# Wide rank matmuls for the first 64 chunks, and edge sums added in operations of one node tile each

## What was changed

In part 0 the ranks are computed in four PSUM banks of up to eight source tiles each. One matmul with the triangle covers all source tiles of a bank, and these four are issued before `cum_ready`; 25 matmuls of 64 columns then add the earlier counts, and VectorE waits once a bank. Part 1 keeps two matmuls a source tile. In the arithmetic on ranks that follows, for both parts, conversions are folded into the operations that use them: five operations fewer in a part. `EDGE_ADDS` had 13 places among the 26 record columns of a tile, with one or two node tiles an addition; it now has every place from 1 to 25, 25 by the diff, with one node tile each.

```diff
--- before.py
+++ after.py
@@ -266,10 +266,13 @@
         WEIGHED = range(2, TC, 3)
         BY_ACT = TC - len(WEIGHED)
         STORES = 4
+        PER_BANK = BANK // EARLY
+        RANKS = [range(j, min(T, j + PER_BANK)) for j in range(0, T, PER_BANK)]
+        assert len(RANKS) == 4
         ZERO_AT = 13
         assert T == ZLATE + NREC
         LOADS = ((0, 6), (6, TC))
-        EDGE_ADDS = (2, 4, 5, 7, 8, 10, 12, 14, 15, 17, 19, 21, 23)
+        EDGE_ADDS = tuple(range(1, TC))
         FROM = 3
         ADD = 1
         PIECES = 6 * 2 * 3
@@ -808,10 +811,22 @@
                     mm = pe.matmul(tot, pick[:, T - 1 - j:2 * T - 1 - j], oh_src[:, j, lo:hi], start=(j == 0), stop=(j == T - 1))
                 mm.then_inc(tot_done, 1)
 
+                if q == 0:
+                    for b, js in enumerate(RANKS):
+                        o = acc[:, b * BANK:b * BANK + len(js) * EARLY].rearrange("p (j c) -> p j c", j=len(js))
+                        pe.matmul(o, triB[:, :], oh_src[:, js[0]:js[-1] + 1, lo:hi], start=True, stop=False,
+                                  skip_group_check=True)
+                    pe.wait_ge(cum_ready, 1)
+                    for b, js in enumerate(RANKS):
+                        for i, j in enumerate(js):
+                            at = b * BANK + i * EARLY
+                            mm = pe.matmul(acc[:, at:at + EARLY], spread[:, j, :], cumB[:, lo:hi], start=False,
+                                           stop=(i == len(js) - 1), skip_group_check=True)
+                        mm.then_inc(rank_done, 1)
+                    continue
                 pe.wait_ge(cum_ready, q + 1)
                 for j in range(T):
-                    if q * T + j >= 4:
-                        pe.wait_ge(rank_taken, q * T + j - 3)
+                    pe.wait_ge(rank_taken, q * T + j - 3)
                     o = acc[:, (j % 4) * BANK:(j % 4) * BANK + hi - lo]
                     pe.matmul(o, triB[:, :], oh_src[:, j, lo:hi], start=True, stop=False)
                     pe.matmul(o, spread[:, j, :], cumB[:, lo:hi], start=False, stop=True).then_inc(rank_done, 1)
@@ -1122,27 +1137,29 @@
                 dve.sem_inc(lists_taken, 1)
 
                 for j in range(T):
-                    dve.wait_ge(rank_done, q * T + j + 1)
+                    if q:
+                        dve.wait_ge(rank_done, len(RANKS) + j + 1)
+                        ranks = acc[:, (j % 4) * BANK:(j % 4) * BANK + hi - lo]
+                    else:
+                        b = j // PER_BANK
+                        if j == RANKS[b][0]:
+                            dve.wait_ge(rank_done, b + 1)
+                        ranks = acc[:, b * BANK + (j - RANKS[b][0]) * EARLY:b * BANK + (j - RANKS[b][0] + 1) * EARLY]
                     if j >= 2:
                         dve.wait_ge(rank_taken, q * T + j - 1)
                     dve.copy_predicated(earlier[j % 2][:, at], oh_src[:, j, at].bitcast(mybir.dt.uint16),
-                                        acc[:, (j % 4) * BANK:(j % 4) * BANK + hi - lo]).then_inc(rank_taken, 1)
+                                        ranks).then_inc(rank_taken, 1)
                 dve.wait_ge(rank_taken, (q + 1) * T)
-                link(dve.tensor_tensor(before[:, at], before[:, at], tf[:, S_LO, at], ALU.add))
-
-                link(dve.tensor_copy(ti[:, 2, at], before[:, at]))
+                link(dve.tensor_tensor(ti[:, 2, at], before[:, at], tf[:, S_LO, at], ALU.add))
                 dve.tensor_scalar(listI[:, 0, at], ti[:, 2, at], P - 1, None, ALU.bitwise_and)
                 link(dve.tensor_scalar(listI[:, 1, at], ti[:, 2, at], P, None, ALU.bitwise_and))
-                dve.tensor_copy(tf[:, WR, at], listI[:, 0, at])
-                link(dve.tensor_copy(tf[:, POS, at], listI[:, 1, at]))
-                link(dve.scalar_tensor_tensor(out=tf[:, S_HI, at], in0=tf[:, WR, at], scalar=float(TC),
-                                              in1=tf[:, S_HI, at], op0=ALU.mult, op1=ALU.add))
-                link(dve.tensor_tensor(tf[:, POS, at], tf[:, POS, at], tf[:, D_LO, at], ALU.mult))
-                link(dve.tensor_tensor(tf[:, POS, at], tf[:, POS, at], tf[:, S_HI, at], ALU.add))
+                dve.scalar_tensor_tensor(out=tf[:, S_HI, at], in0=listI[:, 0, at], scalar=float(TC),
+                                         in1=tf[:, S_HI, at], op0=ALU.mult, op1=ALU.add)
+                link(dve.tensor_tensor(tf[:, POS, at], listI[:, 1, at], tf[:, D_LO, at], ALU.mult))
                 if q == 0:
-                    dve.tensor_copy(stage_rows[:, :, REC].bitcast(I32), tf[:, POS, 0:UNIT])
+                    dve.tensor_tensor(stage_rows[:, :, REC].bitcast(I32), tf[:, POS, 0:UNIT], tf[:, S_HI, 0:UNIT], ALU.add)
                     dve.tensor_copy(stage_rows[:, :, DE:REC], metaX[:, 0:UNIT, 0:MX - 1]).then_inc(first_meta, 1)
-                dve.tensor_copy(metaX[:, at, 4].bitcast(I32), tf[:, POS, at]).then_inc(pos_ready, 1)
+                dve.tensor_tensor(metaX[:, at, 4].bitcast(I32), tf[:, POS, at], tf[:, S_HI, at], ALU.add).then_inc(pos_ready, 1)
 
             for q, (lo, hi) in enumerate(PARTS):
                 record_rows(q, lo, hi)
```

## The computation

```python
# edges are sorted by dst; edge_index = (row, col) = (src, dst)
h = relu(layernorm(x))
x = x + relu(segment_sum((h @ W_lin + b_lin)[col] + edge_attr @ W_edge + b_edge, row))
h = relu(layernorm(x))
deg = segment_sum(w, row)                 # w: edge_weight, and 1 for an added loop per node
dinv = where(deg > 0, rsqrt(deg), 0)
def gcn_conv(h, W, b):
    h = h @ W
    msg = (dinv[row] * w * dinv[col])[:, None] * h[col]
    return segment_sum(msg, row) + b
x = x + gcn_conv(relu(gcn_conv(h, W1, b1)), W2, b2)
```

## The kernel as it stood

| What | Value |
|---|---|
| median of three runs (lowest to highest) | 894.07 us (892.79 to 895.2) |
| the profiled execution | 895.0 us, its span 893.0 us |
| busy, of the span | PE 91%, DVE 61%, ACT 53%, POOL 47% |
| the chain that ended last, by line | PE L996 29%, POOL L534 29%, issue 16%, DMA 12% |
| L534, the scatters | x416, 413.0 us busy, 993 ns each |
| L1299, the edge adds | x325, 90.6 us busy, 282 ns each |
| one L1299 of 128x132, start to start of the next operation (241.43 to 241.64) | 0.21 us |
| one L1299 of 128x66, the same (240.25 to 240.39) | 0.14 us |
| DMA share from 16 to 17, 18 to 19, 19 to 20 and 20 to 21 us | 0.92, 0.69, 0.07, 0.00 |
| PE and DVE busy from 200 to 240 us | 39.93 and 38.09 of 40 us |
| PE and DVE busy from 520 to 560 us | 33.80 and 29.34 of 40 us |

### Profiler output for the unedited kernel

One profiled execution on the slowest core, in us unless ns is written; L12 is line 12 of the kernel. 1 busy time (PEld: TensorE's weight loads), 2 busy tenths in 40 slices (PEclk: granted clock), 3 DMA queues, 4 the chain that ended last, 5 costly groups with the idle time before them and its releaser, 6 DMA issues.

```text
span 893.0 us, 19943 instructions
## 1 busy us (share of the span) xinstructions
PE 814.9 (91%) x5447; PEld 612.5 (69%) x5447; DVE 543.4 (61%) x2341; ACT 473.8 (53%) x1903; POOL 418.5 (47%) x433
## 2 busy tenths in 40 slices
PE   5577699999989989998898979999999999999997
PEld 4226488888989879987787878987555556555554
DVE  7979688899989989997887878965000004000002
ACT  1101797789989988997887868972001002000001
POOL 2677777777777777777777777300000000000000
PEclk9855699999999999999989898999999999999999
DMA  7797868776656676665555555457888886878862
GB/s 259 242 303 251 249 189 210 230 213 176 198 173 199 169 206 160 196 219 166 169 172 169 170 165 166 160 215 267 309 312 300 301 308 226 309 292 306 312 238 74
DMA packets 160357, 199.77 MB, mean 224 GB/s; under 512 B 118286, under 2 KB 127421, under 8 KB 153842
## 3 DMA queue, kind: packets, MB, share of 16 engines
q1 hardware_dynamic: 128600, 135.60, 48.7%
q10 hardware_dynamic: 18298, 48.52, 15.0%
q0 software_dynamic: 13344, 14.54, 5.5%
HBM read 118.83 MB, written 78.75 MB: 221 GB/s over the span
## 4 chain that ended last, share of the span: by engine, by line
PE 37%; POOL 29%; issue 16%; DMA 12%; SPq 2%; DVE 2%; ACT 0%; POOLq 0%; DVEq 0%; ACTq 0%
PE acc L996 29%; POOL records L534 29%; DMA records<-stage 6%; DMA stage<-metaX 6%; PE acc L939 1%; PE acc L882 1%; PE acc L900 1%; PE acc L944 1%; SPq L370 1%; DVE z_sb L1415 1%; PE acc L884 1%; PE acc L934 1%; SPq L417 1%; PE acc L816 0%; PE acc L817 0%
## 5 line engine op out<-in xcount | busy, mean ns | idle before, releaser
L534 POOL DMA_INDIRECT records<-stage x416 | 413.0, 993 | 147.9 <-issue 120.4
L939 PE MATMUL acc<-ohw,ohd 128*128 128x128 f32 (+1 forms) x1300 | 275.5, 295 | 0.0
L708 ACT ACTIVATE arena<-acc 128x256 f32<-128x256 f32 (+1 forms) x625 | 239.4, 383 | 53.6 <-PE acc L944 33.1
L996 PE MATMUL acc<-arena,ohd 128*128 128x447 f32 (+1 forms) x700 | 263.0, 537 | 0.0
L1261 DVE TENSOR_SCALAR ohd<-iotaD,rec 128x128 f32<-128x128 f32 x650 | 194.3, 299 | 57.3 <-PE acc L944 24.4
L944 PE MATMUL acc<-rec,ohs 128*128 128x66 f32 x1300 | 227.7, 258 | 0.0
L996 PEld LDWEIGHTS acc<-arena,ohd 128*128 128x128 f32 x700 | 132.5, 189 | 129.3 <-issue 129.2
L939 PEld LDWEIGHTS acc<-ohw,ohd 128*128 128x128 f32 x1300 | 207.3, 199 | 0.0
L944 PEld LDWEIGHTS acc<-rec,ohs 128*128 128x128 f32 x1300 | 205.7, 199 | 0.3
L1262 DVE TENSOR_SCALAR ohs<-iotaF,rec 128x128 f32<-128x128 f32 x650 | 192.6, 296 | 0.0
L660 ACT ACTIVATE ohw<-ohs,rec 128x128 f32<-128x128 f32 x450 | 182.8, 406 | 14.5 <-DVE ohs L1262 14.5
(11 more groups left out here) (181 smaller groups left out, 449.2 us busy)
## 6 DMA issues: line engine op xcount, KB each, us to landing
arena<-wmat SPq DMA_DIRECT2D x50, 1562.5 KB, 7.4
wmat<-arena ACTq DMA_DIRECT2D x72, 390.5 KB
rec<-records SPq DMA_DIRECT2D x25, 680.0 KB
records<-rec SPq DMA_DIRECT2D x16, 884.0 KB, 5.4
stage<-in_edge_attr_dram SPq DMA_DIRECT2D x103, 128.0 KB
wmat<-arena ACTq DMA_DIRECT2D x24, 391.0 KB
records<-stage POOLq DMA_INDIRECT x416
rec<-records SPq DMA_DIRECT2D x25, 204.0 KB
```

Of the source, the lines that this page charges most:

```text
L534: pool.indirect_dma_start(out=records[:, :], out_offset=bass.IndirectOffsetOnAxis(ap=stage[0:n, k, c, REC:ROW].bitcast(I32), axis=0), in_= ...
L708: act.activation(rows[:, par, :, at:at + n], work[j % 2][:, 0:2 * P].rearrange("p (m n) -> p m n", m=2)[:, :, 0:n], ACT.Copy)
L939: pe.matmul(b[:, P:P + n], ohd[:, s, :], ohw[:, s, P - n:P], start=True, stop=(j < TC - 1), skip_group_check=True)
L996: mm = pe.matmul(acc[:, to:to + n], hslot[:, k, :], wslot[:, k, at:at + n], start=first, stop=False, skip_group_check=True)
```

## Forecast, written ahead of the run

The prediction took the chain of GpSimd's scatters, from part 0's first rows to about 546 us, then the adds after the last tile, to set the end: 894.1 - 4.1 + 1.0 = 891.0 us, range 889.2 to 894.0.

## On the chip

The kernel needs nearly the same time, 0.4% more.

The change made the kernel slower: 898.16 us (median of eight runs, 896.1 to 900.61) against 894.03 us for the kernel before beside it, a ratio of 1.004 with a 95% interval of 1.0023 to 1.0056. The profiled execution took 899.04 us, its span is 896.9 us.

A forecast was written before the change was run, and what follows sets the result against it.

The forecast's parts named there:

- while GpSimd sets the pace this is hidden: Edge adds: 25 cost VectorE 3.5 us a tile instead of 2.7; the extra 0.8 us was to stay hidden behind GpSimd.
- The strongest counter-case: VectorE nearly full; its extra 0.8 us a tile delays TensorE over the last eight or so tiles: 897 us; slower had 0.09.
- The gain in part 0: Start of the scatters: quicker copies and arithmetic in part 0 let the first start at about 21.3 us, 4.1 us earlier.
- The 25 copies: Predicated copies in part 0: with triangle matmuls done ahead they need about 4.3 us, ending at 19.1, 3.2 us saved.
- the arithmetic behind them: Part 0, from the copies to the stage copy: 1.93 us falls to about 1.0 with three linked steps gone, 0.9 us saved.
- The adds after the last tile: After the last tile the adds run in a row before TensorE's turn of the edge sums; there 0.8 us more shows.
- late one-hots in the last two tiles: An add placed near the tile's start delays the one-hots of the last two tiles, costing another 0.2 us.

## Review

### Why the prediction was wrong

**The main cause.** The kernel became slower because the edge adds, now 25 a tile in place of 13, lengthen GpSimd's scatters, and the scatters set the pace. With the new ranks (the wide matmuls of part 0 and the shorter arithmetic) and the old 13 adds the kernel took 891.66 us (0.997 of before, 0.9952 to 0.9987) with the scatters busy 413.2 us; with 25 adds as well it took 898.16 us with the scatters busy 419.1 us; with 25 adds and the old ranks 903.66 us and 421.6 us. With no adds at all, the edge sums left out, the scatters were busy 407.0 us and the kernel took 884.88 us.

**The step that failed** is "while GpSimd sets the pace this is hidden". The forecast had priced 25 adds against 13 in VectorE's time only, 0.8 us a tile, and taken them for free as long as GpSimd sets the pace. But they slow GpSimd itself. A scatter in which an add starts within 0.1 us before to 0.2 us after its own start takes 1,047 ns on average in either kernel, others 966 to 972 ns; of those from 115 us on there were 72 of 350 before and 171 of 346 after. The row that could have warned stood in the page of before: 416 scatters of 993 ns on average, with most of them at 0.95 or 0.96 us in the timeline. Something lengthened the others, and the question what it was had not been asked.

**The strongest counter-case named nearly the right time, 897 us, for another reason.** It had VectorE's extra time delay TensorE over the last tiles. That the number came out near was luck. Twelve unused operations a tile tell the two apart: adding two constant tiles, they took the kernel with new ranks and 13 adds from 891.66 to 903.17 us, with the scatters busy 426.5 us in place of 413.2. Nothing waits for these operations, GpSimd was idle no longer between its first and last scatter (128.3 us, 129.1 without them), and the part behind the last scatter took 328.0 us in place of 327.3. Had VectorE's time delayed the build, it would have shown there or in that idle time, and not in the length of the scatters. Adding a constant to one tile, the twelve took the kernel to 896.48 us and the scatters to 419.1.

**The gain in part 0 was right and a little too small.** Forecast were 4.1 us; the first scatter starts at 20.89 us in place of 25.42, 4.5 us earlier. The 25 copies, with 4.3 us allowed for them, took 3.6 us (15.04 to 18.64), and the arithmetic behind them is 0.9 us shorter, as forecast (1.96 us before, which the forecast wrote as 1.93, and 1.02 after). By the diff four operations go in a part, not the five named with the change: VectorE has 2,341 operations before and 2,333 with the new ranks and 13 adds. Four of its linked steps go, where the forecast counted three. With the old adds the gain is still there at the last scatter (561.98 us in place of 567.06).

**The adds after the last tile cost what was forecast.** From the last tile's copy to the turn of the edge sums 4.72 us pass in place of 3.91: 0.8 us.

**A term was missing in the last tile.** The forecast allowed 0.2 us for late one-hots in the last two tiles and nothing for TensorE's clock; the last tile took 1.5 us more. After the change TensorE is done with the last tile but one before the last records land, stands idle from 571 to 574 us (0.07 us busy), and then has 3.4 us at half its clock; before, it was busy and at 1.00 there. It is not the 25 adds that bring this: the kernel with the new ranks and 13 adds has it too. Its last scatter starts 5.1 us earlier than before, and from there to the end 327.3 us pass in place of 325.9, so its profiled execution is 3.7 us shorter. The medians differ by 2.3 us only; the remaining 1.4 us lie in which executions were profiled (before 895.0 us, 1.0 above the median; with the new ranks 891.25, 0.4 below).

**The sum of the two profiled executions.** The first scatter 4.5 us earlier, the scatters ahead of the last one 5.9 us longer (6.1 with it) and 0.8 us less of a wait among them make the last scatter 0.6 us later; the last tile starts 0.5 us later, takes 1.5 us more, and the adds behind it 0.8 us more: 2.8 us. The last 1.0 us of the 3.9 lies in the passes behind them (282.0 us against 281.0); in the traces of the other kernels that were tried that part took 280.5 to 281.9 us with the same instructions, so a difference of this size is within their spread, and no cause of it was shown.

**What stays open** is the law of the lengthening. Five adds of 494 ns cost the scatters as much as thirteen of 282 ns (413.7 and 413.2 us over 407.0), 25 of 224 ns twice that, and an extra two-input operation of 220 ns more than twice as much as a one-input one of 201 ns (13.3 and 5.9 us for 288 of them). Neither number nor time in flight gives all of these; the two traces suggest that where an operation falls against the scatter's start has a part in it, and no run varied that by itself. The two kinds of extra operation differ in length and in the step that they cost VectorE (0.14 and 0.10 us) as well as in their inputs, so the second input is not shown to be the reason.

### What to carry to other kernels

When one engine's stream of short operations sets the pace, an operation on another engine is not free because that engine has slack: look whether the pace-setter's operations have one duration or two, and what runs beside the long ones. Here splitting an addition into more pieces doubled its price in scatter time (6.2 to 12.1 us), though its elements stayed the same. A part of a change that moves the start of a chain and a part that touches its pace should be timed apart, since the first can hide most of the second.

### What the runs showed of the hardware that was not expected

- Additions with two inputs in SBUF on VectorE lengthen indirect DMAs issued by GpSimd that run at the time: 12 more a tile (288 in the build, 220 ns each) added 13.3 us to 416 scatters, some 46 ns for each addition. The Trainium skill, in "SBUF — State Buffer", section "Who interferes with whom", says that a VectorE instruction with two SBUF inputs contends with a GpSimd instruction that reads SBUF. The traces agree in that such additions lengthen the scatters by these numbers; no run shows the port. The same section of the Trainium skill calls the use of the shared ports an exclusive lock; in the traces the mean meeting costs some 80 ns beside an add of 224 ns, so most meetings cost less than the add's whole length.
- Operations with one SBUF input do it too, but less: 5.9 us for 288 of 201 ns. The same section of the Trainium skill says that `tensor_scalar`, which these operations are, can contend in the modes that use both ports. No run here shows the mode.
- It goes the other way as well: one-hots (one input, 128x128, those of lines 1278 and 1279) that start 0.4 to 0.7 us after a scatter's start take 344 ns on average after the change, those that start from 0.1 us before to 0.4 us after it 284 ns. The adds are hardly ever lengthened.
- A stop of TensorE of 2.9 us, from 571.07 to 574.00, was followed by 3.4 us at 1.2 GHz (granted clock 0.72 and 0.85 in the two stretches of 4 us that hold them), and the last tile took 1.5 us longer. With the new ranks and 13 adds the stop before it was only 1.3 us long, and the 3.4 us at 1.2 GHz and the longer tile were the same.
